# Two attention heads' contexts packed into the halves of one PSUM bank, with changes of schedule around it

### Which function is being tuned?

```python
# outer attention, 16 heads of 64
h = layernorm(x)
q, k, v = h @ Wq + bq, h @ Wk + bk, h @ Wv + bv      # rope on q and k
ctx = softmax(q @ k.T / 8) @ v                       # per head, all 2048 keys
x1 = x + ctx @ Wo + bo
y = layernorm(x1)
# two inner layers, 8 heads of 64, then the hidden layer of 2730
for l in range(2):
    q, k, v = split(shift(y) @ wqkv[l])              # l2norm, rotary on q and k
    y = y + local_attention(q, k, v) @ wo[l]         # windows of 512, this and the one before
    a, g = split(layernorm(shift(y)) @ w1[l] + b1[l])
    y = y + (a * gelu(g)) @ w2[l] + b2[l]
out = x1 + y
```

### What was edited?

Context: v of two heads without ones between them; four matmuls of 64 output rows a step, values of head A and B into rows 0 to 63 and 64 to 127 of one bank, sums by a tile of ones likewise into the second. One log of 128 rows replaces two of 64, one multiply of 128 rows two of 64. The context follows three steps behind, with none at the third step of a slice and two at the second. Stage 1: VectorE normalizes in place of GpSimd, values are projected three tiles later, constants come in few loads. Output projection: four x tiles in place of three. Hidden layer: the last unit's a and g columns share one weight tile. Inner attention: order of projections, rotations and norms.

```diff
 def pe_ctx(e, g, n):
     s, kc = divmod(n, 16)
     e.wait_ge(*ex.at(g, n))
-    if kc == 0 and (g or s):
-        e.wait_ge(*cx_ev.at(*(g, s - 1) if s else (g - 1, 3)))
     for h in range(2):
-        m = e.matmul(CX[:, h * 512:(h + 1) * 512], v_ones(va, kc, g, h),
+        if kc == 0 and h == 0 and (g or s):
+            e.wait_ge(*cx_ev.at(*((g, s - 1) if s else (g - 1, 3)), 0))
+        m = e.matmul(CX[64 * h:64 * h + 64, 0:512], va[:, kc, g, h, :],
+                     E[n % 4][:, h * 512:(h + 1) * 512], start=kc == 0, stop=kc == 15)
+    for h in range(2):
+        if kc == 0 and h == 0 and (g or s):
+            e.wait_ge(*cx_ev.at(*((g, s - 1) if s else (g - 1, 3)), 1))
+        m = e.matmul(CX[64 * h:64 * h + 64, 512:1024], ones,
                      E[n % 4][:, h * 512:(h + 1) * 512], start=kc == 0, stop=kc == 15)
...
 def pe_outer(e):
...
-                    if n >= 2:
-                        pe_ctx(e, g, n - 2)
-                    elif g >= 1:
-                        pe_ctx(e, g - 1, n + 62)
+                    r = n % 16
+                    behind = (3, 2) if r == 1 else () if r == 2 else (3,)
+                    for d in behind:
+                        if n >= d:
+                            pe_ctx(e, g, n - d)
+                        elif g >= 1:
+                            pe_ctx(e, g - 1, n - d + 64)
...
-            e.activation(lden[0:64, :], CA[64:128, :], AF.Ln).then_inc(*dn_l.up(g, s, 0))
-            e.activation(lden[64:128, :], CB[0:64, :], AF.Ln).then_inc(*dn_l.up(g, s, 1))
+                e.activation(lden, CB, AF.Ln).then_inc(*dn_l.up(g, s, 1))
...
-            for h, c in ((0, CA), (1, CB)):
-                p = slice(64 * h, 64 * h + 64)
-                e.tensor_tensor(ctxT[p, g, s * 512:(s + 1) * 512], c[p, :], rden[p, :],
-                                ALU.mult).then_inc(*cx_out.up(g, s, h))
+            e.tensor_tensor(ctxT[:, g, s * 512:(s + 1) * 512], CA, rden,
+                            ALU.mult).then_inc(*cx_out.up(g, s, 1))
...
 def sp_ln1(e):
...
-            for nm, sb in CONSTS[1:]:
-                e.dma_start(sb, dconst[nm]).then_inc(*cst.up(nm, by=16))
...
+            e.dma_start(par, dw["par"]).then_inc(*cst.up("par", by=16))
+            e.dma_start(cosO, dconst["cosO"]).then_inc(*cst.up("cos", by=16))
+            e.dma_start(sinO, dconst["sinO"]).then_inc(*cst.up("sin", by=16))
...
+        def dve_ln1_apply(e, t):
+            e.wait_ge(*rrs.at(0, t))
+            if t >= 2:
+                e.wait_ge(*h_tp.at(t - 2))
+            e.tensor_scalar(h1[t % 2], xt[t % 3], bnm[:, t % 2, 0:1], rstd[:, t % 2:t % 2 + 1],
+                            ALU.subtract, ALU.mult).then_inc(*h_rdy.up(t))
...
 def pe_ln1(e):
...
-                if t >= 1:
-                    e.wait_ge(*hT_ev.at(t - 1))
-                    pe_v(e, t - 1)
+                if t >= 4:
+                    e.wait_ge(*hT_ev.at(t - 4))
+                    pe_v(e, t - 4)
...
 def pe_ffn_in(e, l, ms):
...
-                    for i, f in ((0, f_a), (1, f_g)):
+                    for i, f in ((0, f_a), (1, f_g))[:1 if u == NU - 1 else 2]:
```

More of the change, by code:

```diff
@@ L20 @@
 NU = 22
+W1_TILES = 2 * NU - 1
 def _outer_rope_tables():
@@ L122, in host_weights @@
     o["wo_i"] = np.ascontiguousarray(w["L0_ffn_wo"].reshape(2, 4, 128, 1024))
[L123 to L124 removed]
     w1 = w["L0_ffn_w1"]
[L127 to L128 removed]
     def ut(M):
[L130 to L133, removed]
+        t = M.reshape(2, 8, 128, -1, 128)
+        return np.ascontiguousarray(t.transpose(0, 3, 2, 1, 4).reshape(2, -1, 128, 1024))
+    full = (NU - 1) * 128
+    last = np.zeros((2, 1024, 128), np.float32)
+    last[:, :, :HID - full] = w1[:, :, full:HID]
+    last[:, :, 64:64 + HID - full] = w1[:, :, HID + full:]
+    o["w1a_t"] = ut(w1[:, :, :full])
+    o["w1g_t"] = ut(w1[:, :, HID:HID + full])
+    o["w1l_t"] = ut(last)
     b1 = w["L0_ffn_b1"]
     b1a = np.zeros((2, NU * 128), np.float32); b1a[:, :HID] = b1[:, :HID]
[L136 to L138 removed]
+    b1g = np.zeros((2, NU * 128), np.float32); b1g[:, :full] = b1[:, HID:HID + full]
+    b1g[:, full + 64:full + 64 + HID - full] = b1[:, HID + full:]
     w2p = np.zeros((2, NU * 128, 1024), np.float32)
@@ L142, in host_weights @@
     o["w2_t"] = np.ascontiguousarray(t.transpose(0, 3, 2, 1, 4).reshape(2, 8, 128, NU * 128))
-    o["b2_dm"] = np.ascontiguousarray(w["L0_ffn_b2"].reshape(2, 8, 128).transpose(0, 2, 1))
-    two = lambda a: np.ascontiguousarray(np.concatenate([a, a], 1).reshape(2, 128, 1))
-    halves = lambda a: np.concatenate([a[:, 32:], a[:, :32]], 1)
+    cols = lambda v: v.reshape(v.shape[0], -1, 128).transpose(2, 0, 1).reshape(128, -1)
+    two = lambda v: np.concatenate([v, v], 1).T
+    halves = lambda v: np.concatenate([v[:, 32:], v[:, :32]], 1)
     qs, ks = w["L0_ffn_q_scale"], w["L0_ffn_k_scale"]
[L148 to L151, removed]
+    o["par"] = np.ascontiguousarray(np.concatenate(
+        [cols(w["L0_attn_bq"][None]), cols(w["L0_attn_bk"][None]), cols(b1a), cols(b1g),
+         cols(w["L0_ffn_b2"]), cols(w["L0_ffn_ln_g"]), cols(w["L0_ffn_ln_b"]),
+         two(qs), two(halves(qs)), two(ks), two(halves(ks))], 1))
     o["qks_rep"] = np.ascontiguousarray(np.broadcast_to(
@@ L233, in build_program @@
         BANK = [t[:, h * 512:(h + 1) * 512] for t in (SC[0], SC[1], CX, FL) for h in range(2)]
[L236 to L245, removed]
+        mats = SB("mats", [128, 640], BF16); matsf = SB("matsf", [128, 256], F32)
+        idb, R_OT, R_IT, hsum, mean = [mats[:, i * 128:(i + 1) * 128] for i in range(5)]
+        idf, swap = matsf[:, 0:128], matsf[:, 128:256]
+        par = SB("params", [128, 160], F32)
+        bq_sb, bk_sb = par[:, 0:8], par[:, 8:16]
+        layers = lambda a, n: par[:, a:a + 2 * n].rearrange("p (l n) -> p l n", l=2)
+        b1a_sb, b1g_sb, b2_sb = layers(16, NU), layers(60, NU), layers(104, 8)
+        lng_sb, lnb_sb = layers(120, 8), layers(136, 8)
+        qs_sb, qsr_sb, ks_sb, ksr_sb = [par[:, a:a + 2] for a in (152, 154, 156, 158)]
+        ones = SB("ones", [128, 64], BF16)
         eps5 = SB("eps5", [128, 1], F32); eps18 = SB("eps18", [128, 1], F32)
@@ L255, in build_program @@
         outer = contextlib.ExitStack()
-        va = SB("va", [128, NT, 8, 3, 64], BF16, outer)
+        va = SB("va", [128, NT, 8, 2, 64], BF16, outer); SB("pad4", [128, NT, 8, 64], BF16, outer)
         qT = [SB(f"qT{i}", [128, N], BF16, outer) for i in range(2)]
@@ L265, in build_program @@
         t1 = [SB(f"t1_{i}", [128, 512], F32, outer) for i in range(2)]
+        fourth = contextlib.ExitStack()
+        xt3 = SB("xt3", [128, 1024], F32, fourth)
+        fourth.close()
         t2 = [SB(f"t2_{i}", [128, 512], F32, outer) for i in range(2)]
@@ L364, in sp_ln1 @@
             sp_x_tile(e, 0)
+            e.dma_start(mats, dconst["mats"]).then_inc(*idl.up("idb", by=16))
             sp_x_tile(e, 1)
-            e.dma_start(idb, dconst["idb"]).then_inc(*idl.up("idb", by=16))
+            sp_x_tile(e, 2)
             e.dma_start(b_rep, dw["bv_rep"]).then_inc(*bvr.up("bv", by=16))
-            sp_x_tile(e, 2)
-            for nm, sb in CONSTS[1:]:
-                e.dma_start(sb, dconst[nm]).then_inc(*cst.up(nm, by=16))
[L371 to L381, removed]
+            e.dma_start(par, dw["par"]).then_inc(*cst.up("par", by=16))
+            e.dma_start(cosO, dconst["cosO"]).then_inc(*cst.up("cos", by=16))
+            e.dma_start(sinO, dconst["sinO"]).then_inc(*cst.up("sin", by=16))
+            sp_x_tile(e, 3)
+            e.dma_start(matsf, dconst["matsf"]).then_inc(*cst.up("matsf", by=16))
+            e.dma_start(qks, dw["qks_rep"]).then_inc(*cst.up("all", by=16))
+            for t in range(4, NT):
                 sp_x_tile(e, t)
@@ L405, in dve_ln1 @@
             e.memset(ln125, float(np.log(0.125))).then_inc(*ini.up("ln125"))
-            e.memset(va[:, :, :, 1, :], 1.0).then_inc(*ini.up("ones"))
-            for t in range(NT + 2):
+            for t in range(NT + 5):
                 if t < NT:
@@ L410, in dve_ln1 @@
                     dve_row_stats(e, 0, t, xt[t % 3])
[L411 to L432, removed]
-            dve_bound(e, 0)
+                if 1 <= t <= NT:
+                    dve_ln1_apply(e, t - 1)
+                if t >= 5:
+                    if t == 5:
+                        e.wait_ge(*bvr.at("bv"))
+                    dve_v_evict(e, t - 5)
+                s, r = divmod(t - 6, 4)
+                if t >= 6:
+                    for j in (2 * s, 2 * s + 1):
+                        if r == 0:
+                            dve_qk_raw(e, 0, j)
+                        elif r == 1:
+                            dve_qk_sin(e, 0, j)
+                        elif r == 2:
+                            dve_qk_max(e, 0, j)
+            dve_bound(e, 0)
+        def dve_ln1_apply(e, t):
[4 more added lines that the diff above has]
+                            ALU.subtract, ALU.mult).then_inc(*h_rdy.up(t))
         def dve_v_evict(e, t):
@@ L456, in pool_ln1 @@
```

(144 more changed lines are left out.)

95 lines of the change are left out of this document (47 added, 48 removed).

### Where does the old version spend its time?

How to read it: one execution, slowest core, us unless ns; L and a number is a source line. 1 busy time by engine, 2 the same in 40 slices (tenths; PEclk the granted TensorE clock), 3 DMA queues, 4 the chain that set the end, 5 groups by cost and what they waited for, 6 DMA issues and landing times.

```text
span 2612.2 us, 32153 instructions; the slowest of 8 cores (2590.8 to 2612.2 us)
## 1 busy us (share of the span) xinstructions
PE 2186.6 (84%) x10000; PEld 872.2 (33%) x10000; DVE 969.3 (37%) x1416; ACT 1189.3 (46%) x1460; POOL 833.0 (32%) x1008
## 2 busy tenths in 40 slices
PE   4888888888887776668699999997666699999995
PEld 1322222222222332223244444442222244444443
DVE  3543434444321654555422222214555522222213
ACT  1159888988897224666332111103667423111100
POOL 4542222222211535555511431124556611221100
PEclk8889999999999998889799999999999899999996
DMA  6230000000011520002344445440002154545446
GB/s 145 57 65 9 4 6 9 9 1 1 1 57 23 169 71 9 9 5 37 58 68 61 76 74 78 91 71 9 9 5 37 23 87 59 78 72 76 67 80 233
DMA packets 62369, 136.81 MB, mean 52 GB/s; under 512 B 10112, under 2 KB 12544, under 8 KB 62208
## 3 DMA queue, kind: packets, MB, share of 16 engines
q0 software_dynamic: 44928, 86.00, 22.2%
q1 hardware_dynamic: 17280, 48.75, 5.9%
HBM read 203.93 MB, written 16.78 MB: 84 GB/s over the span
## 4 chain that ended last, share of the span: by engine, by line
PE 64%; ACT 9%; issue 8%; DVE 7%; DMA 6%; POOL 3%; SPq 1%; DVEq 0%; ACTq 0%; POOLq 0%
PE SC L1480 21%; PE CX L679 7%; PE CX L1542 6%; PE FL L1542 6%; PE SC L665 5%; PE FL L565 4%; PE FL L985 4%; ACT E L713 3%; PE SC L949 2%; DMA x1s<-xt 2%; DMA out<-xr 2%; PE SC L492 1%; PE CX L1158 1%; PE FL L1212 1%; ACT Ei L1133 1%
## 5 line engine op out<-in xcount | busy, mean ns | idle before, releaser
L1480 PE MATMUL SC<-hn,w 128*128 128x512 bf16 x2816 | 630.7, 387 | 49.8 <-ACT hn L1394 18.3
L713 ACT ACTIVATE E<-SC,negB 128x1024 bf16<-128x1024 f32 x512 | 544.5, 1118 | 67.5 <-PE SC L665 65.1
L1480 PEld LDWEIGHTS SC<-hn,w 128*128 128x128 bf16 x2816 | 279.1, 99 | 400.9 <-issue 92.1
L679 PE MATMUL CX<-E,va 128*128 128x512 bf16 x1024 | 314.1, 389 | 34.6 <-DVE CB L743 33.8
L1493 ACT ACTIVATE gg<-SC,b1g_sb 128x512 bf16<-128x512 f32 x176 | 120.7, 687 | 472.9 <-PE SC L1480 472.8
L1507 DVE SCALAR_TENSOR_TENSOR h<-SC,b1a_sb,gg 128x512 bf16<-128x512 f32 x176 | 132.0, 751 | 506.9 <-ACT gg L1493 506.9
L665 PE MATMUL SC<-qT,kT 64*128 64x512 bf16 x1024 | 205.2, 395 | 51.3 <-ACT E L713 47.7
L1133 ACT ACTIVATE Ei<-SC,negBi 128x1024 bf16<-128x1024 f32 x144 | 155.1, 1086 | 105.2 <-PE SC L1122 104.9
L565 PE MATMUL FL<-hT,wqk 128*128 128x512 bf16 x512 | 181.6, 392 | 1.4 <-DVE qmax L621 1.2
L1450 POOL DMA_DIRECT2D w<-w1g_t x88 | 46.7, 530 | 395.4 <-PE SC L1480 395.4
L601 POOL TENSOR_TENSOR sq<-qraw 128x512 bf16<-128x512 bf16 x64 | 66.3, 1038 | 306.8 <-DVE qraw L576 306.8
(11 more groups left out here) (139 smaller groups left out, 2604.4 us busy)
## 6 DMA issues: line engine op xcount, KB each, us to landing
w<-w1a_t POOLq DMA_DIRECT2D x88, 256.0 KB, 5.2
w<-w1g_t POOLq DMA_DIRECT2D x88, 256.0 KB, 4.1
w<-w_t POOLq DMA_DIRECT2D x64, 352.0 KB, 5.6
xt<-x SPq DMA_DIRECT2D x32, 512.0 KB, 4.6
x1s<-xt SPq DMA_DIRECT2D x16, 512.0 KB, 5.5
xr<-x1s SPq DMA_DIRECT2D x16, 512.0 KB, 5.5
out<-xr SPq DMA_DIRECT2D x16, 512.0 KB, 6.2
wqi<-wqkv_qk POOLq DMA_DIRECT2D x16, 256.0 KB, 4.5
```

Source lines behind the costliest of these rows:

```text
L679: m = e.matmul(CX[:, h * 512:(h + 1) * 512], v_ones(va, kc, g, h), E[n % 4][:, h * 512:(h + 1) * 512], start=kc == 0, stop=kc == 15)
L713: e.activation(E[n % 4], SC[n % 2], AF.Exp, bias=negB[:, g % 2:g % 2 + 1], scale=0.125).then_inc(*ex.up(g, n))
L1480: m = e.matmul(ps, w1[slot][:, c * 128:(c + 1) * 128], hn[:, c, hf * 512:(hf + 1) * 512], start=c == 0, stop=c == 7)
```

### What were the times without the change?

| | |
|---|---|
| time, median of 3 | 2606.53 us (2605.73 to 2611.33) |
| profiled execution | 2613.78 us, span of its slowest core 2612.2 us |
| busy TensorE / ScalarE / VectorE / GpSimd | 2186.6 / 1189.3 / 969.3 / 833.0 us |
| granted TensorE clock, first 60 us / 60 to 120 us / 280 to 560 us | 0.86 / 0.91 / 0.99 |
| TensorE busy from 280 to 420 us | 123.73 of 140 us |
| ScalarE busy from 280 to 420 us | 124.80 of 140 us |
| first exp of the outer attention starts at | 158.28 us |

### Faster or slower?

The kernel now needs 2.9% less time.

The changed kernel takes 2531.65 and 2531.80 us against 2608.58 us (2605.73 to 2611.33): ratio 0.9705, 95% interval 0.9682 to 0.9729, about 77 us less. In some executions of most of these kernels the cores of one die ran at a lower granted clock (0.79 in two of the changed kernel's, which took 2846 and 2849 us); they are left out of every comparison, and where the only profile is such a one, cores of the other die are read.

A forecast was written before the change was run, and what follows sets the result against it. ScalarE and TensorE were taken as nearly level in the outer attention, GpSimd's normalization as pacing the first stage. 2606.5 - 50 - 33 - 14 - 5 gave about 2505 us, range 2460 to 2570.

The forecast's parts named there:

- four terms of the sum: Whole kernel: outer attention 50 us less, first stage 33, last hidden unit 14, the rest 5.
- a term 61 us too good: First stage: normalization moved from GpSimd to VectorE and fewer loads, about 33 us less.
- one 37 us too small: The rest of the kernel (fourth x tile, inner order): put at 5 us less.
- The outer stage, forecast 50 us less: Outer attention: from about 672 us to about 620, ScalarE losing logs and most of its idle time.
- 20 us for the log that packing saves ScalarE: Outer attention: ScalarE loses one log a slice, 32 x 0.63 = 20 us.
- idle time at the turnover: Outer attention: context one step later, one skipped at the turnover; ScalarE loses most of its 67.5 us idle.
- The halves of the two heads overlap: Outer context matmuls: if halves overlap like the score pair, four cost 0.44 to 0.66 us.
- the 1.0 to 1.25 that the forecast allowed: Outer attention: TensorE's step in us with rotations if the halves overlap; 1.08 before.
- 540 to 617 us for TensorE: Outer attention: TensorE's total need after the change if the two heads' halves overlap.
- Stage 1, forecast 33 us less: First stage: GpSimd's normalization paces it, 16 x 3.78 us; VectorE takes over, thirty loads become seven.
- The last hidden unit, forecast 14 us less: Hidden layer: the last unit loses 64 matmuls of 0.22 us, 14 us.
- All else, forecast 5 us less: Rest of the kernel, fourth x tile and inner order: put at 5 us together.

### Why was the prediction right, and by which wrong terms?

The forecast was 2505 us, range 2460 to 2570; the kernel took 2531.7 us against 2608.6 us, ratio 0.9705. Direction and range held. Of the four terms of the sum, two came out at about their size (one of them by a wrong account of its parts), one had the wrong sign, and one was short by 37 us. That the sum came within 27 us is in part luck: a term 61 us too good and one 37 us too small nearly offset each other.

**Main cause.** The largest part of the gain, about 43 of 77 us, is the turnover of a slice in the outer attention, where one group of 512 queries ends and the next takes over the banks; it is not the packing of two heads into one bank. Before, the first context matmul of a new slice waited for VectorE's copy of the old one (33.8 us of TensorE over 29 turnovers, 1.9 us at the longest), with the next scores queued behind it, so that ScalarE stood idle too. The change moves three things at once: the context comes three steps behind with none at the third step of a slice, VectorE copies ahead of its other work, and ScalarE's log and exp of the reciprocals stand apart. The wait is gone (1.0 us). With these three put back alone the kernel took 2572.1 and 2578.9 us, 40 to 47 us more, and the outer stage went from 628.0 to 670 us. About 35 of these 42 us lie in the steps around TensorE's wait, 7.5 around log and exp; which of the first two moves ends the wait was not separated. With the packing undone alone it took 2525.3 to 2530.2 us: nothing lost. The granted clock does not make these 42 us: with the old turnover put back alone its mean stayed at 1.00 on the core read, and they were lost all the same. In the kernel before it did fall behind some turnovers (mean 0.97 over the stage, two steps of 1.9 and 1.7 us in place of 1.08 behind the longest wait); what that added there was not separated.

**The outer stage, forecast 50 us less.** It was 46.3 us less (674.3 to 628.0). The size was right and its parts were not. The sum put down 20 us for the log that packing saves ScalarE, and the rest for idle time at the turnover. Measured with parts undone one by one: turnover about 43 us, waiting for each copied bank by itself, which the forecast did not name, 10 us (with one wait for both: stage 672.6 against 662.4 us, both with the old turnover and unpacked), packing a loss of 9 us (619.1 us unpacked, 628.0 packed); 2 us stay unexplained. The halves of the two heads overlap, as forecast: four matmuls take 0.56 us against 0.53 for two full ones. The log's 20 us were saved too (the steps around it took 22.6 us less packed than unpacked), and more than that was lost in the other steps, by the passage between shapes: a full matmul followed by 64-column ones takes 0.32 us to the next start, followed by full ones 0.22. A step with a projection is 1.20 us, at the upper end of the 1.0 to 1.25 that the forecast allowed, and TensorE is busy 139.4 of 140 us. (The forecast's 540 to 617 us for TensorE do not come from that step: 512 of them are 512 to 640 us. The stage took 628.) Unpacked, a step is 1.07 us and ScalarE sets the pace (132.9 of 140 us). Of the 9 us, packing gives back 6 behind the last exp (97.5 us to the inner values against 103.4), so that end to end nothing can be told apart.

**Stage 1, forecast 33 us less.** This step failed: it became 27.6 us longer (158.8 to 186.4). The forecast held that GpSimd's normalization paces the stage, 3.78 us a tile, and that it would simply be gone, and did not ask what stands ahead of it on its new engine. (The row of the trace that it read does not show the pace either: GpSimd was busy 60.4 us there and idle 60.2 us for ScalarE's result; and the 33 us are given without a sum.) On VectorE it came behind an eviction that waits for TensorE's values of the tile before, so that TensorE and VectorE took turns, with 3.3 to 4.5 us of TensorE idle a tile from the sixth on (80.3 us in all, 51.4 before), and the granted clock from 60 to 120 us was 0.85 (0.91 before). With VectorE's evictions and its share of the first pair's projections moved behind by one tile, and nothing else, the stage took 128.3 us, the clock was 1.00 and the kernel took 2472.5 to 2481.3 us. So that order cost 58 us, and with it mended the new stage 1 as a whole is 30 us shorter than before (158.8 to 128.3), near the forecast. What the faster engine, the later values and the fewer loads give of these 30 was not separated.

**The last hidden unit, forecast 14 us less.** 16.7 us over the two layers' hidden stretches (8.7 and 8.0), with 64 matmuls fewer on the page. The size is right by the two traces only; that the matmuls are the cause is argued, since it was not undone alone.

**All else, forecast 5 us less.** It was 42: the output projection 14.3 us, of which 6 come with packing, and the inner attention 13.7 and 14.1. The 5 us stood for the order there and the fourth x tile, without a look at the waits. With TensorE's old order of projections, rotations and norms put back alone the kernel took 2558.4 and 2560.7 us, and the stretches from the first inner exp to the first gelu went back to 262.6 and 264.6 us (265.0 and 264.6 before, 251.3 and 250.5 changed). The other 8 us of the output projection, with a fourth x tile, were not isolated: VectorE's wait for GpSimd's sum of x and bias fell from 26.0 to 5.1 us between the profiles, which argues for the tile and is not shown.

The miss of 27 us is, nearly, what is left of these: stage 1 was 61 us worse than its term, the rest 37 us better, the outer stage 4 worse, the last unit 3 better, 25 us in all.

The Trainium skill (TensorE: Matmul & The Clock Gate, Part 3) says that matmuls whose outputs lie in different column groups run at once, at a few ns apiece; the trace agrees on the overlap (a pair of 64 columns lasts 0.41 us where one matmul lasts 0.38, two pairs take 0.56 us to the next start) and adds 0.10 us where the shape changes.

### What carries over to other kernels?

When an operation moves to a faster engine, read what stands ahead of it in that engine's order: if that waits for the engine you want to feed, the two take turns, and 3 us saved a tile can become 28 us lost over the stage. Where two engines are nearly level, a change that relieves one and costs the other 0.1 us a step is no gain; the gain lies in the waits that stall both, and here the new schedule around the accumulator's turnover gave 43 us and the new layout nothing. A forecast that comes true in total can be wrong in most of its terms. A bundle of changes is judged by stretches and by undoing its parts, not by its total.

### What did the runs show of the hardware?

- Passing from one shape of matmul to another costs about 0.10 us on TensorE: full to full 0.22 us to the next start, full to 64-row or 64-column 0.31 to 0.32, 64-column to 64-row 0.32, a 64-row pair to full 0.32 to 0.33, a 64-column pair to the next 64-column pair 0.21 to 0.26. A step of scores, projection and packed context has three such passages, the old step two. The rows of the weight loads go with it: with the shape kept, the next load starts 0.21 us ahead of its matmul (504.14 and 504.35 us in the kernel before), after a change together with it (504.12 and 504.13; packed, 522.41 and 522.41), and one load lasts 0.10 us. That the passage costs just this load, no longer hidden, fits and was not tested.
- Behind a wait of 1.92 us in dense work the granted clock fell: 1.00 through the wait itself, then 0.71 and 0.55 over the next 4.5 us, and 1.00 again. Two steps took 1.93 and 1.73 us for 1.08, so about 1.5 us were lost beside the wait's own length. Such a fall does not follow every wait: behind one of 1.32 us, with the old turnover put back alone, the clock stayed at 1.00.
